# A recommendation tower with three cross layers on one core: rows gathered in smaller groups, replicas copied within SBUF, products placed elsewhere in a step

## The chip, the cores and the metric

The kernel runs on one core of a Trainium2 chip. The metric is the device time of the core in microseconds (us). The median of 3 runs of the kernel before is 813.69 us (810.33 to 814.65).

## What is computed

For each of B = 512 examples, 39 table rows of 16 floats are looked up and stacked to e[b, j, d]. Three cross layers and a small network follow, all in float32:

```python
def _cin_layer(X0, Xi, W, b):                  # H = 128
    Wr = W.reshape(H, F0_, Fi)
    return jnp.einsum('hjk,bjd,bkd->bhd', Wr, X0, Xi) + b[None, :, None]
e = jnp.stack([tbl_f[ids[:, f]] for f in range(39)], axis=1)
Xi = X0 = e
for W, b in Ws:                                # three layers
    Xi = _cin_layer(X0, Xi, W, b)
    res.append(Xi.sum(axis=2))
h = jnp.concatenate([jnp.concatenate(res, axis=1), dense_ctx], axis=1)
h = jnp.maximum(h @ W_top1 + b_top1, 0.0)      # 400 -> 512
h = jnp.maximum(h @ W_top2 + b_top2, 0.0)      # 512 -> 256
y = h @ W_top3
```

## The kernel before, in words

**Units.** The 512 x 16 pairs (b, d) are the columns. A step s is 32 examples or 512 columns (16 steps), a tile t is 128 columns (4 tiles a step, 64 in all), a chunk c is 128 examples (4 steps). A bank k is one PSUM bank of the second layer: 4 fields of 128 outputs, 10 banks to a tile, the last with 3 fields. The position `at` of a bank in its step runs from 0 to 39.

**Rows.** GpSimd (POOL) gathers the rows of a chunk with one indirect DMA for each field, 128 rows each (L255), into `emb`, which has room for two chunks. Chunks 0 and 1 are gathered ahead of tile 0, chunks 2 and 3 between the adds of tiles 0 to 31. TensorE turns a chunk in four parts (`turn_emb`, L304), ScalarE copies each part to `x0_sb` (`copy_emb`, L555; fields as partitions), and SyncE (SP) stores it to a scratch tensor in DRAM, 39 rows (L213) and then the first 19 rows once more behind them (L214), so that any run of 39 rows from row 0 to 19 exists.

**First layer.** By its symmetry the layer needs only products of field j with field j + i for i = 0 to 19. Three shifts of 39 rows fill 117 partitions. SP loads for each step 8 tensors `rep` of up to 117 rows of 2 KB from the scratch (`load_rep`, L223): one with row 0's run three times and seven with the shifts. VectorE (DVE) makes 7 products from them (`l0_products`, L486) into a ring of 6, and TensorE (PE) multiplies each with weights (`l0_product`, L322) into one bank `acc0`. ScalarE (ACT) and DVE split the sum into a head and a tail (L571, L492) for the second layer.

**Second layer.** For each bank PE runs three matmuls (L338 to L340) into one of 4 banks `y_ps`. ACT takes banks 2, 5 and 8 (L605), DVE the seven others (L510, L513, L516): each field's 128 outputs are scaled by x0 of that field and collected in `prod`. Only 4 banks lie between PE and its readers. When DVE has ended a tile, POOL adds up its lanes (`add_up`, L265 to L272), which DVE and ACT wait for two tiles later.

**Third layer.** PE multiplies the added tile with a block form of x0 (`g_product`, L347; the blocks are made by ACT, L578), ACT copies it to `g_sum` (L590), and 39 matmuls for each half of the examples (L354) end it. The top network follows the last tile.

**Order.** Each engine's order is written out by hand. In a step, DVE makes the next step's products at `DVE_L0` = 0, 3, 7, 10, 14, 17, 21, PE uses them at `PE_L0` = 3, 6, 10, 13, 17, 20, 24. PE turns a chunk's rows in tiles 1 to 4 of the chunk ahead, and the scalars `x0_p` in tiles 6 to 9 (`turn_x0p`, L313), each after bank 8. Ahead of tile 0, PE turns the weights (L299), ACT copies them (L548), and the weights are loaded on SP's queue with everything else; PE and ACT start when all constants have landed.

Of the kernel before, what the change touches and what calls it, by code (L numbers as in the profile page):

```python
# [30 lines left out]
ROWS_X0 = NF + ND - 1  # L31

# [21 lines left out]
PE_TURN = 8  # L54
EMB_TILE, X0P_TILE = 1, 6
# [16 lines left out]
PROD = ACT_PER_TILE + LANES  # L72

# [7 lines left out]
def build(nc, dense_ctx, ids, tables, w_top1, b_top1, w_top2, b_top2, w_top3, w0, b0, w1, b1, w2, b2,  # L81
          ident_in, mask_in, out):
    ctx = ExitStack()
    with ctx:
# [8 lines left out]

        x0_dram = nc.dram_tensor("x0_scratch", [ROWS_X0, B * D], F32).ap()
# [49 lines left out]
        ld_idx = sem("ld_idx")  # L144
        gathered = [sem(f"gathered{c}") for c in range(CH)]
        first_stored, x0_stored = sem("first_stored"), sem("x0_stored")
        ld_rep = [sem("ld_rep_even"), sem("ld_rep_odd")]
# [41 lines left out]
        def x0_scalar(t, j):  # L189
            return x0_p[:, (t // TPC) % 2, t % TPC, j:j + 1]  # L190
# [4 lines left out]
        def _(sp):  # L195
            sp.dma_start(idx[:], ids.rearrange("(c p) f -> p c f", p=P)).then_inc(ld_idx, 16)
            sp.dma_start(ident[:], ident_in).then_inc(ld_const, 16)
# [13 lines left out]
            def store_x0(c, cols, semaphore):  # L211
                dst = slice(c * (P * D) + cols.start, c * (P * D) + cols.stop)
                sp.dma_start(x0_dram[0:NF, dst], x0_sb[0:NF, cols]).then_inc(semaphore, 16)  # L213
                sp.dma_start(x0_dram[NF:ROWS_X0, dst], x0_sb[0:ROWS_X0 - NF, cols]).then_inc(semaphore, 16)  # L214

            def load_rep(s):
                for t in range(1 + NT0):
                    first = DPT * max(t - 1, 0)
                    n = min(DPT, ND - first)
                    rows = x0_dram[first:first + NF, s * N:(s + 1) * N]  # L220
                    src = bass.AP(tensor=rows.tensor, offset=rows.offset, dep_tracking_offset=rows.dep_tracking_offset,
                                  ap=[[B * D if t > 0 else 0, n], [B * D, NF], [1, N]])
                    sp.dma_start(rep[0:n * NF, s % 2, t], src).then_inc(ld_rep[s % 2], 16)  # L223

            sp.wait_ge(x0_made, 4)
            store_x0(0, slice(0, N), first_stored)
            sp.wait_ge(first_stored, 32)
            load_rep(0)
            store_x0(0, slice(N, P * D), x0_stored)
            sp.wait_ge(x0_stored, 32)  # L230
            load_rep(1)
            for s in range(2, STEPS):
                c = s // SPC
                if s % SPC == 0:

                    sp.wait_ge(x0_made, 4 * c + 4)
                    store_x0(c, slice(0, P * D), x0_stored)
                    sp.wait_ge(x0_stored, 32 * c + 32)

                sp.wait_ge(z_ready, NT0 * (s - 1))  # L240
                load_rep(s)
# [11 lines left out]
        def _(pool):  # L253
            def gather(c, f):
                pool.indirect_dma_start(  # L255
                    out=emb[:, c % 2, f, :], out_offset=None, in_=tables[f],
                    in_offset=bass.IndirectOffsetOnAxis(ap=idx[:, c, f:f + 1].bitcast(U32), axis=0)
                ).then_inc(gathered[c], 16)
# [15 lines left out]
            pool.wait_ge(ld_idx, 16)  # L274
            for c in range(2):
                for f in range(NF):
                    gather(c, f)
            for t in range(TILES):
                c, i = divmod(t, TPC)
                add_up(t)  # L280
                if c + 2 < CH:
                    if i == 0:
                        pool.wait_ge(emb_turned, 4 * c + 4)
                    for f in range(NF * i // TPC, NF * (i + 1) // TPC):
                        gather(c + 2, f)

        @block.tensor
        def _(pe):
# [18 lines left out]
            def turn_x0p(c, part):
                if part == 0:
                    pe.wait_ge(x0_made, 4 * c + 4)
                wait(pe, x0p_made, 4 * c + part)  # L310
                for m in range(TPS):
                    g = part * TPS + m
                    mm = pe.transpose(turn_x0[:, m * P:(m + 1) * P], x0_sb[:, g * P:(g + 1) * P], ident[:])  # L313
                mm.then_inc(x0_turned, 1)
# [44 lines left out]
            pe.wait_ge(ld_const, 16 * 6)  # L359
            pe.wait_ge(w0_staged, 2 * ND - 1)  # L360
            for g in range(len(turns)):
                if g == W0_TURNS:
                    pe.wait_ge(ld_w1, 16)
                if g == W0_TURNS + W_TURNS:
                    pe.wait_ge(ld_w2, 16)
                turn_weights(g)
            pe.wait_ge(w_copied, len(turns))
            pe.wait_ge(w_tailed, W_TURNS)
            pe.wait_ge(gathered[0], 16 * NF)
            for part in range(4):  # L370
                turn_emb(0, part, y_ps[part])
            for t in range(NT0):
                l0_product(0, t)
            for part in range(SPC):
                turn_x0p(0, part)

            for t in range(TILES):
                c, i = divmod(t, TPC)
                s, g = divmod(t, TPS)
                for k in range(BANKS):  # L380
                    at = g * BANKS + k
                    y_bank(t, k)
                    if s + 1 < STEPS and at in PE_L0:
                        l0_product(s + 1, PE_L0.index(at))
                    if k == PE_G and t >= G_LAG:
                        g_product(t - G_LAG)
                    if k == PE_TURN and c + 1 < CH:
                        if 0 <= i - EMB_TILE < 4:
                            part = i - EMB_TILE
                            if part == 0:  # L390
                                pe.wait_ge(gathered[c + 1], 16 * NF)
                                pe.wait_ge(x0p_made, 4 * c + 4)
                            pe.wait_ge(x0_made, 4 * (c + 1) + part)
                            turn_emb(c + 1, part, turn_x0)
                        if 0 <= i - X0P_TILE < 4:
                            turn_x0p(c + 1, i - X0P_TILE)
# [45 lines left out]
        def _(dve):  # L442
            nc.vector.memset(x0_sb[:], 0.0).then_inc(consts_made, 1)

# [11 lines left out]
            dve.wait_ge(ld_const, 16 * 6)  # L456
# [66 lines left out]
            for t in range(TILES):  # L523
                s, g = divmod(t, TPS)
                for k in range(BANKS):
                    at = g * BANKS + k
                    if k in DVE_BANKS:
                        y_bank(t, k)
                    if s + 1 < STEPS:
                        if at in DVE_L0:  # L530
                            l0_products(s + 1, DVE_L0.index(at))
                        if at == DVE_X1T:
                            x1_tails(s + 1)
                        if at == DVE_Z0:
                            sum_x1(s + 1)
# [4 lines left out]
        def _(act):  # L540
            act.wait_ge(ld_const, 16 * 6)
# [10 lines left out]
            def copy_emb(c, part, bank):  # L552
                act.wait_ge(emb_turned, c * 4 + part + 1)
                dst, src = x0_parts(bank, part)
                nc.scalar.activation(dst, src, ACT.Copy).then_inc(x0_made, 1)  # L555

            def copy_x0p(c, part):
# [50 lines left out]
            for g in range(len(turns)):  # L608
                copy_turned(g)
# [74 lines left out]
```

## Time and profile before

| | us |
|---|---|
| median of 3 runs (lowest, highest) | 813.69 (810.33, 814.65) |
| the profiled execution, its own time | 810.06 |
| its span, first to last instruction | 808.2 |
| PE busy | 680.8 (84%) |
| DVE busy | 606.8 (75%) |
| ACT busy | 343.7 (43%) |
| POOL busy | 441.0 (55%) |
| mean granted TensorE clock | 0.951 of full |

Busy time counts instructions from start to end, and matmuls overlap, so PE's share is no measure of its peak. POOL's gathers count with the time that the engine needs to issue them. "Idle before" is the idle time of an engine ahead of an instruction, with the instruction that ended it.

### The profile page before, as it was taken

The page shows a single profiled execution, that of the slowest core. Times are in us where ns is not written, and L with a number is a line of the kernel's source. Part 1 is how long each engine was busy: PE and PEld are TensorE (multiplying, and loading weights), DVE is VectorE, ACT ScalarE, POOL GpSimd, SP SyncE. Part 2 cuts the span into 40 slices and gives each one's busy share as a digit, 9 for nine tenths or more (in the row PEclk, how much of TensorE's full clock was granted, in tenths as well). Part 3 has the DMA queues.
Part 4 walks back from the last instruction along what each step waited for, and adds up shares of the span by engine and source line. Part 5 has one row for each costly group of instructions (what it writes and reads, how often), then busy time and mean ns, then how long its engine had stood idle before and what let it go on. Part 6 is the DMA issues. An engine that isn't in the chain of part 4 may idle for free.

```text
span 808.2 us, 9798 instructions
## 1 busy us (share of the span) xinstructions
PE 680.8 (84%) x2697; PEld 482.4 (60%) x2697; DVE 606.8 (75%) x1934; ACT 343.7 (43%) x1041; POOL 441.0 (55%) x416
## 2 busy tenths in 40 slices
PE   0610427999999999999999999999999999999998
PEld 0510114666676767676666786666666666667673
DVE  2300216999999999999999829999999999999700
ACT  0610012554544445545454515554555444456402
POOL 6777702676767676676767424444444444545600
PEclk9955677999999999999999999999999999999999
DMA  8114321221121212221212111010101012000000
GB/s 304 11 12 66 64 74 73 66 78 43 58 41 56 46 51 47 73 49 48 50 46 54 41 38 55 26 73 21 71 24 74 22 74 77 1 0 1 0 1 0
DMA packets 24592, 40.69 MB, mean 50 GB/s; under 512 B 5847, under 2 KB 9111, under 8 KB 24108
## 3 DMA queue, kind: packets, MB, share of 16 engines
q1 hardware_dynamic: 19546, 38.79, 13.4%
q0 software_dynamic: 4992, 1.29, 4.0%
q8 instruction: 21, 0.34, 0.2%
q14 instruction: 33, 0.27, 0.1%
HBM read 38.16 MB, written 1.90 MB: 50 GB/s over the span
## 4 chain that ended last, share of the span: by engine, by line
PE 52%; DVE 30%; DMA 5%; POOL 4%; issue 4%; SPq 4%; ACT 0%; DVEq 0%
DVE prod L516 15%; PE acc L322 11%; DVE z_ring L486 11%; PE y_ps L338 10%; PE y_ps L340 9%; PE y_ps L339 9%; POOL emb L255 4%; PE z_ps L354 4%; SPq L223 4%; PE g_ps L347 4%; DMA x_scratch<-x_sb 2%; PE y_ps L412 2%; DMA rep<-x_scratch 2%; DVE prod L510 1%; DVE prod L513 1%
## 5 line engine op out<-in xcount | busy, mean ns | idle before, releaser
L516 DVE SCALAR_TENSOR_TENSOR prod<-y_ps,x_p,prod 128x128 f32<-128x128 f32 x1600 | 437.4, 341 | 51.2 <-PE y_ps L340 47.8
L605 ACT ACTIVATE prod<-y_ps,x_p 128x128 f32<-128x128 f32 x768 | 219.6, 369 | 328.6 <-PE y_ps L340 328.5
L338 PE MATMUL y_ps<-w_head,x_head 128*128 128x512 f32 (+1 forms) x640 | 309.8, 484 | 1.1
L265 POOL TENSOR_TENSOR prod<-prod 128x896 f32<-128x896 f32 x64 | 135.8, 2121 | 266.8 <-DVE prod L516 266.3
L339 PE MATMUL y_ps<-w_tail,x_head 128*128 128x512 f32 (+1 forms) x640 | 249.1, 389 | 0.0
L340 PE MATMUL y_ps<-w_head,x_tail 128*128 128x512 f32 (+1 forms) x640 | 249.0, 389 | 0.0
L322 PE MATMUL acc<-z_ring,w_tiles 117*128 117x512 f32 (+1 forms) x224 | 122.0, 631 | 81.4 <-DVE z_ring L486 80.7
L255 POOL DMA_INDIRECT emb<-in_tbl,idx x156 | 150.2, 963 | 45.0 <-issue 38.2
L486 DVE TENSOR_TENSOR z_ring<-rep 117x512 f32<-117x512 f32 (+1 forms) x112 | 122.4, 1097 | 53.0 <-DMA rep<-x_scratch 53.0
L338 PEld LDWEIGHTS y_ps<-w_head,x_head 128*128 128x128 f32 x640 | 120.6, 188 | 60.3 <-DVE prod L516 39.6
L339 PEld LDWEIGHTS y_ps<-w_tail,x_head 128*128 128x128 f32 x640 | 121.1, 189 | 42.1 <-issue 21.6
L340 PEld LDWEIGHTS y_ps<-w_head,x_tail 128*128 128x128 f32 x640 | 120.6, 188 | 26.6
L322 PEld LDWEIGHTS acc<-z_ring,w_tiles 117*128 117x128 f32 (+1 forms) x224 | 38.9, 193 | 112.7 <-DVE z_ring L486 105.2
L267 POOL TENSOR_TENSOR prod<-prod 128x384 f32<-128x384 f32 x64 | 74.0, 1157 | 5.0
L578 ACT ACTIVATE x_blk<-x_p,mask 128x156 f32<-128x156 f32 x128 | 68.1, 591 | 0.0
L269 POOL TENSOR_TENSOR prod<-prod 128x256 f32<-128x256 f32 x64 | 51.6, 806 | 5.0
L347 PE MATMUL g_ps<-x_blk,x_p 128*128 128x320 f32 x128 | 44.9, 432 | 0.0
L590 ACT ACTIVATE g_sum<-g_ps 128x320 f32<-128x320 f32 x64 | 29.7, 464 | 18.7 <-PE g_ps L347 17.2
L354 PE MATMUL z_ps<-g_sum,w_tiles 128*128 128x256 f32 x156 | 35.2, 380 | 0.5 <-ACT g_sum L590 0.5
L354 PEld LDWEIGHTS z_ps<-g_sum,w_tiles 128*128 128x128 f32 x156 | 29.4, 190 | 6.0 <-ACT g_sum L590 1.0
L272 POOL TENSOR_TENSOR x_p<-prod 128x128 f32<-128x128 f32 x64 | 29.3, 457 | 5.0
L347 PEld LDWEIGHTS g_ps<-x_blk,x_p 128*128 128x128 f32 x128 | 24.1, 188 | 11.5 <-issue 7.2
(53 smaller groups left out, 235.2 us busy)
## 6 DMA issues: line engine op xcount, KB each, us to landing
rep<-x_scratch SPq DMA_DIRECT2D x112, 234.0 KB
g_sum<-in_L_rec_W SPq DMA_DIRECT2D x2, 2496.0 KB, 13.7
emb<-in_tbl,idx POOLq DMA_INDIRECT x156, 3.6
rep<-x_scratch SPq DMA_DIRECT2D x16, 156.0 KB
x_scratch<-x_sb SPq DMA_DIRECT2D x3, 312.0 KB
rep<-in_W_top SPq DMA_DIRECT2D x1, 768.0 KB, 4.7
z_ring<-in_L_rec_W SPq DMA_DIRECT2D x1, 760.5 KB, 4.5
rep<-in_W_top SPq DMA_DIRECT2D x1, 512.0 KB, 5.4
```

The source lines that it names most:

```text
L255: pool.indirect_dma_start(out=emb[:, c % 2, f, :], out_offset=None, in_=tables[f], in_offset=bass.IndirectOffsetOnAxis(ap=idx[:, c, f:f + ...
L265: nc.gpsimd.tensor_tensor(buf[:, 0:7], buf[:, 0:7], buf[:, 7:14], ALU.add).then_inc(pool_done, 1)
L267: nc.gpsimd.tensor_tensor(buf[:, 0:3], buf[:, 0:3], buf[:, 3:6], ALU.add).then_inc(pool_done, 1)
L322: mm = pe.matmul(acc0[:], w0_tiles[0:r, t], z_ring[0:r, n % Z_RING], start=t == 0, stop=t == NT0 - 1)
L338: pe.matmul(dst, head, wh, start=True, stop=False)
L339: pe.matmul(dst, head, wt, start=False, stop=False)
L340: pe.matmul(dst, tail, wh, start=False, stop=True).then_inc(y_ready, 1)
L347: pe.matmul(g_ps[:, 0:NG * GB], x2_p[:, t % X2_RING], x0_blk[:, s % 2, g].rearrange("p j b -> p (j b)"), start=True, stop=True).then_inc(g ...
L354: mm = pe.matmul(z2_ps[:, half * HALF_B:(half + 1) * HALF_B], w2_tiles[:, j], g_sum[:, j, :], start=j == 0, stop=j == NF - 1)
L486: nc.vector.tensor_tensor(z_ring[0:r, n % Z_RING], rep[0:r, s % 2, 0], rep[0:r, s % 2, 1 + t], ALU.mult).then_inc(z_ready, 1)
L516: nc.vector.scalar_tensor_tensor(lane, src, x0_scalar(t, j), lane, ALU.mult, ALU.add).then_inc(dve_done, 1)
L605: nc.scalar.activation(prod[:, t % 2, i], y_ps[(t * BANKS + k) % SLOTS][:, m * H:(m + 1) * H], ACT.Copy, scale=x0_scalar(t, j)).then_inc(a ...
```

## The change

- Gathers go in 7 groups of (chunk, first row, end row, tiles): two of 32 rows ahead of tile 0, one of 64 rows in tiles 0 to 4, two of 64 in tiles 5 to 11 and 12 to 17, two of 128 in tiles 18 to 27 and 30 to 41. That makes 273 gathers for 156. A group's gathers follow the adds of the tile they are spread to.
- The first 19 fields of a group are copied behind its 39 by ACT (`wrap`), so one turn gives all 58 rows. Fields are turned per step: 16 transposes of 32 rows, then one copy, then 4 transposes for the scalars, at banks 2 and 6 of tile `EMB_TILE[s]`.
- The scratch in DRAM is gone. A step's replicas are 23 copies of 39 rows of 2 KB from `x0_sb` to `rep`, within SBUF, on SP's queue; for steps 0 and 1 ACT's queue issues 11 of them. Each replica has its own semaphore.
- The products of the next step stand at other positions, with a later list while step 0 or 1 runs.
- The loads of identity, W1 and W2 are issued by ACT; the turn of step 0 stands between the turns of W1 and W2; PE waits for the identity only.

```diff
-PE_L0 = (3, 6, 10, 13, 17, 20, 24)
-DVE_L0 = (0, 3, 7, 10, 14, 17, 21)
-ACT_X1 = 25
-DVE_X1T, DVE_Z0 = 29, 33
+GATHERS = [(0, 0, 32, None), (0, 32, 64, None), (0, 64, 128, range(0, 5)), (1, 0, 64, range(5, 12)),
+           (1, 64, 128, range(12, 18)), (2, 0, 128, range(18, 28)), (3, 0, 128, range(30, 42))]
+EMB_TILE = {1: 1, 2: 5, 3: 8, 4: 12, 5: 15, 6: 18, 7: 21, 8: 28, 9: 31, 10: 34, 11: 38, 12: 42, 13: 45, 14: 49, 15: 53}
+EMB_AT, X0P_AT = 2, 6
+DVE_L0 = (15, 16, 17, 18, 25, 26, 27)
+PE_L0 = (18, 19, 21, 22, 28, 29, 30)
+ACT_X1, DVE_X1T, DVE_Z0 = 32, 34, 36
+LATE = (0, 1)
+DVE_L0_LATE = (27, 28, 29, 30, 31, 33, 34)
+PE_L0_LATE = (30, 31, 32, 33, 34, 35, 36)
+ACT_X1_LATE, DVE_X1T_LATE, DVE_Z0_LATE = 38, 39, 39
...
+        def load_rep(eng, s, t):
+
+            first = DPT * max(t - 1, 0)
+            for i in range(min(DPT, ND - first)):
+                row = first + i if t > 0 else 0
+                eng.dma_start(rep[i * NF:(i + 1) * NF, s % 2, t], x0_sb[row:row + NF, s % 2]).then_inc(ld_rep[s % 2][t], 16)
...
+            for s in range(STEPS):
+                sp.wait_ge(x0_made, s + 1)
+
+                wait(sp, z_ready, NT0 * (s - 1))
+                for t in range(0, 1 + NT0, 2 if s < 2 else 1):
+                    load_rep(sp, s, t)
...
             for t in range(TILES):
                 add_up(t)
+                for g, first, last in gathers_at(t):
+                    c, _, r1, _ = GATHERS[g]
+                    if first == 0 and c >= 2:
+
+                        pool.wait_ge(emb_turned, SPC * (c - 2) + r1 // BS)
+                    for f in range(first, last):
+                        gather(g, f)
...
+            def turn_emb(s):
+                c, r = s // SPC, s % SPC * BS
+                g = group_of(s)
+                pe.wait_ge(gathered_hi[g], 16 * (NF - WRAP))
+                pe.wait_ge(wrapped, g + 1)
+                wait(pe, x0p_made, s)
+                for d in range(D):
+                    mm = pe.transpose(turn_x0[0:ROWS_X0, d * BS:(d + 1) * BS], emb[r:r + BS, c % 2, :, d],
+                                      ident[r:r + BS, r:r + BS])
                 mm.then_inc(emb_turned, 1)
...
+            def copy_emb(s):
+                act.wait_ge(emb_turned, s + 1)
+
+                wait(act, z_ready, NT0 * (s - 1))
+                wait(act, x0_turned, s - 1)
+                nc.scalar.activation(x0_sb[:, s % 2].rearrange("j (b d) -> j d b", d=D),
+                                     turn_x0[0:ROWS_X0, :].rearrange("j (d b) -> j d b", d=D), ACT.Copy).then_inc(x0_made, 1)
```

## Rows read from the trace of the kernel before

**Rows 1.** Windows: us, busy and (instructions) per engine, granted clock, DMA share, GB/s

```profile
107.00:109.90 2.90, 0.04 (x1) 0.00 (x0) 0.00 (x0) 1.31 (x5) 0.00 (x0) 1.00 0.20 74
109.90:126.30 16.40, 0.00 (x0) 0.00 (x0) 0.69 (x2) 0.00 (x0) 0.00 (x0) 0.50 0.20 73
126.30:130.30 4.00, 3.95 (x7) 2.49 (x8) 3.22 (x13) 0.00 (x0) 0.00 (x0) 0.50 0.20 74
204.00:733.60 529.60, 504.33 (x1999) 360.18 (x1998) 483.38 (x1522) 259.63 (x812) 297.00 (x270) 1.00 0.16 46
```

**Rows 2.** The chain of waits ahead of the steady part: start, us, what

```profile
50.90 2.37 DMA emb<-in_tbl,idx
...
58.52 3.73 DMA x_scratch<-x_sb
...
110.61 14.97 DMA rep<-x_scratch
```

**Rows 3.** Timeline of SP's queue: start, us, instructions

```profile
58.08 0.39 SPq L213 DMA_DIRECT2D x_scratch<-x_sb  x1
...
62.26 17.05 SPq L223 DMA_DIRECT2D rep<-x_scratch  x8
```

**Rows 4.** Timeline of DVE: first product of tiles 0, 8, 60, 61 and 62

```profile
104.98 0.35 DVE L510 SCALAR_TENSOR_TENSOR prod<-y_ps,x_p,b_rows 128x128 f32<-128x128 f32 x1 [2.35 <-PE y_ps L340]
...
204.01 0.34 DVE L510 SCALAR_TENSOR_TENSOR prod<-y_ps,x_p,b_rows 128x128 f32<-128x128 f32 x1
...
733.64 0.35 DVE L510 SCALAR_TENSOR_TENSOR prod<-y_ps,x_p,b_rows 128x128 f32<-128x128 f32 x1
...
740.81 0.34 DVE L510 SCALAR_TENSOR_TENSOR prod<-y_ps,x_p,b_rows 128x128 f32<-128x128 f32 x1
...
748.16 0.34 DVE L510 SCALAR_TENSOR_TENSOR prod<-y_ps,x_p,b_rows 128x128 f32<-128x128 f32 x1
```

**Rows 5.** Groups: busy us, mean ns, idle before; the last from ACT's timeline (start, us)

```profile
L354 PE MATMUL z_ps<-g_sum,w_tiles 128*128 128x256 f32 x156 | 35.2, 380 | 0.5 <-ACT g_sum L590 0.5
...
L555 ACT ACTIVATE x_sb<-turn_x 39x512 f32<-39x512 f32 x12 | 12.9, 1076 | 0.0
...
L486 DVE TENSOR_TENSOR z_ring<-rep 117x512 f32<-117x512 f32 (+1 forms) x112 | 122.4, 1097 | 53.0 <-DMA rep<-x_scratch 53.0
...
32.06 5.12 ACT L548 ACTIVATE w_tiles<-y_ps 128x512 f32<-128x512 f32 x10 [0.22 <-PE y_ps L299]
```

**Rows 6.** Timeline of POOL and DVE in tile 12, and POOL in tile 7

```profile
243.85 2.11 POOL L265 TENSOR_TENSOR prod<-prod 128x896 f32<-128x896 f32 x1 [1.31 <-DVE prod L516]
...
244.65 1.86 DVE L486 TENSOR_TENSOR z_ring<-rep 117x512 f32<-117x512 f32 x1
...
195.95 2.12 POOL L265 TENSOR_TENSOR prod<-prod 128x896 f32<-128x896 f32 x1 [3.05 <-DVE prod L516]
...
200.04 0.46 POOL L272 TENSOR_TENSOR x_p<-prod 128x128 f32<-128x128 f32 x1
```

**Rows 7.** Line L486 (ns min/median/max), and PE's waits from 140 to 760 us

```profile
L486 DVE TENSOR_TENSOR z_ring<-rep x112: 673/762/1877, 91.6 to 718.1; 117x512 f32<-117x512 f32 x96, 78x512 f32<-78x512 f32 x16
...
PE acc L322 <- DVE z_ring L486: 25.7, 36, 1.2
```

**Rows 8.** The chain in the steady part: pieces of two and of four instructions of PE

```profile
447.75 0.86 PE acc L322 x2
...
143.97 0.44 PE turn_x L304 x4
```

**Rows 9.** POOL's lines: ns min/median/max, and the wait between gathers (us, times, longest)

```profile
L255 POOL DMA_INDIRECT emb<-in_tbl,idx x156: 940/944/1237, 3.2 to 449.6; - x156
...
POOL emb L255 <- issue: 38.2, 128, 0.3
...
L265 POOL TENSOR_TENSOR prod<-prod x64: 2095/2122/2177, 135.7 to 763.5; 128x896 f32<-128x896 f32 x64
...
L272 POOL TENSOR_TENSOR x_p<-prod x64: 452/458/467, 140.1 to 767.7; 128x128 f32<-128x128 f32 x64
```

More of the change, by code:

```diff
@@ L31 @@
 ROWS_X0 = NF + ND - 1
+WRAP = ND - 1
 JPB = 4
@@ L72, with group_of, gathers_at @@
 PROD = ACT_PER_TILE + LANES
+def group_of(s):
+    c, r = s // SPC, s % SPC * BS
+    return next(g for g, (gc, r0, r1, _) in enumerate(GATHERS) if gc == c and r0 <= r < r1)
+def gathers_at(t):
+    for g, (_, _, _, tiles) in enumerate(GATHERS):
+        if tiles is not None and t in tiles:
+            i = t - tiles.start
+            yield g, NF * i // len(tiles), NF * (i + 1) // len(tiles)
 def wait(eng, sem, value):
@@ L143, in build @@
                                                            sem("ld_top"), sem("ld_dense"))
[L144 to L147, printed above, removed]
+        ld_idx0, ld_idx = sem("ld_idx0"), sem("ld_idx")
+        ld_ident = sem("ld_ident")
+        gathered_lo = [sem(f"gathered_lo{g}") for g in range(len(GATHERS))]
+        gathered_hi = [sem(f"gathered_hi{g}") for g in range(len(GATHERS))]
+        wrapped = sem("wrapped")
+        ld_rep = [[sem(f"ld_rep{q}_{t}") for t in range(1 + NT0)] for q in range(2)]
         out_stored = sem("out_stored")
@@ L195, in _, with load_idx @@
         def _(sp):
-            sp.dma_start(idx[:], ids.rearrange("(c p) f -> p c f", p=P)).then_inc(ld_idx, 16)
-            sp.dma_start(ident[:], ident_in).then_inc(ld_const, 16)
+            def load_idx(g):
+                c, r0, r1, _ = GATHERS[g]
+                sp.dma_start(idx[0:r1 - r0, g], ids[c * P + r0:c * P + r1]).then_inc(ld_idx0 if g == 0 else ld_idx, 16)
+            load_idx(0)
+            sp.dma_start(w0_raw, w0).then_inc(ld_w0, 16)
+            for g in range(1, len(GATHERS)):
+                load_idx(g)
+            sp.dma_start(b1_rows[:], b1.unsqueeze(0).to_broadcast([P, H])).then_inc(ld_const, 16)
             sp.dma_start(mask[:], mask_in).then_inc(ld_const, 16)
@@ L209, in _ @@
                 sp.dma_start(bias_top[:, t:t + 1], b_.rearrange("(p o) -> p o", o=1)).then_inc(ld_dense, 16)
[L211 to L241, printed above, removed]
+            for s in range(STEPS):
[3 more added lines that the diff above has]
+                    load_rep(sp, s, t)
             sp.wait_ge(z_ready, NT0 * (STEPS - 1))
@@ L253, in _, with gather @@
         def _(pool):
-            def gather(c, f):
+            def gather(g, f):
+                c, r0, r1, _ = GATHERS[g]
                 pool.indirect_dma_start(
-                    out=emb[:, c % 2, f, :], out_offset=None, in_=tables[f],
-                    in_offset=bass.IndirectOffsetOnAxis(ap=idx[:, c, f:f + 1].bitcast(U32), axis=0)
-                ).then_inc(gathered[c], 16)
+                    out=emb[r0:r1, c % 2, f, :], out_offset=None, in_=tables[f],
+                    in_offset=bass.IndirectOffsetOnAxis(ap=idx[0:r1 - r0, g, f:f + 1].bitcast(U32), axis=0)
+                ).then_inc((gathered_lo if f < WRAP else gathered_hi)[g], 16)
             def add_up(t):
@@ L272, in add_up @@
                 nc.gpsimd.tensor_tensor(x2_p[:, t % X2_RING], buf[:, 0], buf[:, 2], ALU.add).then_inc(x2_made, 1)
[L274 to L277, printed above, removed]
+            pool.wait_ge(ld_idx0, 16)
+            for g, (_, _, _, tiles) in enumerate(GATHERS):
+                if g == 1:
+                    pool.wait_ge(ld_idx, 16 * (len(GATHERS) - 1))
+                if tiles is None:
+                    for f in range(NF):
+                        gather(g, f)
             for t in range(TILES):
-                c, i = divmod(t, TPC)
                 add_up(t)
[L281 to L285, printed above, removed]
+                for g, first, last in gathers_at(t):
[3 more added lines that the diff above has]
+                    for f in range(first, last):
+                        gather(g, f)
         @block.tensor
@@ L300, in turn_weights, with turn_x0p @@
                 mm.then_inc(w_turned, 1)
-            def turn_emb(c, part, bank):
-                for m in range(4):
-                    mm = pe.transpose(bank[0:NF, m * P:(m + 1) * P], emb[:, c % 2, :, 4 * part + m], ident[:])
-                mm.then_inc(emb_turned, 1)
[L307 to L313, printed above, removed]
+            def turn_emb(s):
+                c, r = s // SPC, s % SPC * BS
+                g = group_of(s)
[5 more added lines that the diff above has]
+                                      ident[r:r + BS, r:r + BS])
+                mm.then_inc(emb_turned, 1)
+            def turn_x0p(s):
+                pe.wait_ge(x0_made, s + 1)
+                for g in range(TPS):
+                    mm = pe.transpose(turn_x0[:, g * NF:(g + 1) * NF], x0_sb[0:NF, s % 2, g * P:(g + 1) * P],
+                                      ident[0:NF, 0:NF])
                 mm.then_inc(x0_turned, 1)
@@ L364, in _ @@
                 if g == W0_TURNS + W_TURNS:
+                    turn_emb(0)
                     pe.wait_ge(ld_w2, 16)
                 turn_weights(g)
+            turn_x0p(0)
+            for t in range(NT0):
+                l0_product(0, t)
             pe.wait_ge(w_copied, len(turns))
             pe.wait_ge(w_tailed, W_TURNS)
[L369 to L375, printed above, removed]
             for t in range(TILES):
-                c, i = divmod(t, TPC)
                 s, g = divmod(t, TPS)
@@ L382, in _ @@
                     y_bank(t, k)
-                    if s + 1 < STEPS and at in PE_L0:
-                        l0_product(s + 1, PE_L0.index(at))
+                    l0_at = PE_L0_LATE if s in LATE else PE_L0
+                    if s + 1 < STEPS and at in l0_at:
+                        l0_product(s + 1, l0_at.index(at))
                     if k == PE_G and t >= G_LAG:
                         g_product(t - G_LAG)
[L387 to L396, printed above, removed]
+                    for s_, tile in EMB_TILE.items():
+                        if tile == t and k == EMB_AT:
+                            turn_emb(s_)
+                        if tile == t and k == X0P_AT:
+                            turn_x0p(s_)
                     first = (t * BANKS + k - L2_FIRST) * L2_PER_BANK
@@ L550, in copy_turned, with wrap, copy_x0p @@
                                      ACT.Copy).then_inc(w_copied, 1)
[L552 to L557, printed above, removed]
-                act.wait_ge(x0_turned, c * SPC + part + 1)
-                if part == 0 and c >= 2:
-                    act.wait_ge(dve_done, DVE_PER_TILE * TPC * (c - 1))
-                    act.wait_ge(act_done, ACT_PER_TILE * TPC * (c - 1))
-                nc.scalar.activation(x0_p[:, c % 2, part * TPS:(part + 1) * TPS, :],
-                                     turn_x0[:].rearrange("p (g j) -> p g j", g=TPS)[:, :, 0:NF],
+            def wrap(g):
+                c, r0, r1, _ = GATHERS[g]
+                act.wait_ge(gathered_lo[g], 16 * WRAP)
+                nc.scalar.activation(emb[r0:r1, c % 2, NF:ROWS_X0], emb[r0:r1, c % 2, 0:WRAP], ACT.Copy).then_inc(wrapped, 1)
+            def copy_emb(s):
[4 more added lines that the diff above has]
+                                     turn_x0[0:ROWS_X0, :].rearrange("j (d b) -> j d b", d=D), ACT.Copy).then_inc(x0_made, 1)
+            def copy_x0p(s):
+                act.wait_ge(x0_turned, s + 1)
+                wait(act, dve_done, DVE_PER_TILE * TPS * (s - 2))
+                wait(act, act_done, ACT_PER_TILE * TPS * (s - 2))
+                wait(act, blk_made, s - 2)
+                nc.scalar.activation(x0_p[:, s % 3].rearrange("p g j -> p (g j)"), turn_x0[:, 0:TPS * NF],
                                      ACT.Copy).then_inc(x0p_made, 1)
@@ L608, in _ @@
             for g in range(len(turns)):
+                if g == W0_TURNS + W_TURNS:
+                    wrap(0)
+                    copy_emb(0)
+                    act.wait_ge(x0_made, 1)
+                    for t in range(1, 1 + NT0, 2):
+                        load_rep(act, 0, t)
                 copy_turned(g)
-            act.wait_ge(consts_made, 1)
-            for part in (0, 2):
-                copy_emb(0, part, y_ps[part])
+            copy_x0p(0)
+            act.wait_ge(ld_const, 16 * 5)
             x1_heads(0)
-            for part in range(SPC):
-                copy_x0p(0, part)
             for t in range(TILES):
-                c, i = divmod(t, TPC)
                 s, g = divmod(t, TPS)
@@ L625, in _ @@
                     y_bank(t, k)
-                    if s + 1 < STEPS and g * BANKS + k == ACT_X1:
+                    if s + 1 < STEPS and g * BANKS + k == (ACT_X1_LATE if s in LATE else ACT_X1):
                         x1_heads(s + 1)
+                    for s_, tile in EMB_TILE.items():
+                        if tile == t and k == ACT_BANKS[0]:
+                            copy_emb(s_)
+                            if s_ == 1:
+                                act.wait_ge(x0_made, 2)
+                                for r in range(1, 1 + NT0, 2):
+                                    load_rep(act, 1, r)
+                        if tile == t and k == ACT_BANKS[-1]:
+                            copy_x0p(s_)
+                        if tile == t + 1 and k == ACT_BANKS[-1] and group_of(s_) > group_of(s_ - 1):
+                            wrap(group_of(s_))
                     if g < 2:
```

59 lines of the change are left out of this document (21 added, 38 removed).

## The prediction

> **What bounds the kernel now.** I read the chain of waits first, then windows, then the timelines. Two parts differ.
>
> Ahead of the steady part the chain is transfers and POOL. 39 gathers of chunk 0 end at 50.9 us and land 2.37 us later; the turned rows go to the scratch in 3.73 us; 8 replica loads follow; DVE starts tile 0 at 105.0, and everything stops again until the second step's replicas land at 110.61 + 14.97 = 125.6 [rows 2, 4]. The first 8 loads hold SP's queue for 17.05 us [rows 3]. In the window of that last wait PE is idle and the DMA share is 0.20 of 16 engines [rows 1].
>
> In the steady part DVE starts tile 8 at 204.01 and tile 60 at 733.64: 529.6 us for 13 steps, in which PE is busy for 504.3 and DVE for 483.4 [rows 1, 4]. The third layer's first half lies in it, 35.2/2 = 17.6 us of PE [rows 5], of which some 17 show. That leaves 512.6/13 = 39.4 us a step. Tiles 61 and 62, with no products beside them, follow each other by 7.35 us [rows 4]. So PE's own need per step is 4 x 7.35 = 29.4, plus 7 first-layer matmul pairs of 0.86 = 6.0, to 6.3 with their gaps, plus a chunk's 32 turns at 0.44/4 = 0.11 us over 4 steps = 0.9 [rows 8]: 36.6. The missing 2.8 us come from a coupling. A product made while POOL adds takes 1.86 us beside POOL's 2.11 us add, where the shortest takes 0.673 [rows 6, 7], and PE waited 25.7 us in 36 waits for products [rows 7], with only 4 banks of slack.
>
> **The change, part by part.**
>
> Price of a gather. This decides most, and no row shows one of fewer than 128 rows. One of 128 costs 0.944 us plus a gap of 38.2/128 = 0.30 = 1.25 [rows 9]. Bounds: the gap is paid by every instruction; the rest may shrink with the rows in full (0.30 + 0.944/4 = 0.54 for 32 rows, 0.78 for 64) or not at all (1.25). The nearest rows that show how POOL time goes with size are its adds: 896 columns take 2122 ns and 128 take 458 [rows 9], so 2.17 ns a column and 0.18 us fixed. With 0.18 fixed and 0.76 in proportion a gather costs 0.30 + 0.18 + 0.19 = 0.67 for 32 rows and 0.86 for 64. I take these.
>
> What is known against it: the Trainium skill, page "DMA: Bandwidth & Descriptors", section on the anatomy of a DMA on the gpsimd path, says that descriptor generation is small and that many descriptors can be emitted before their cost shows. By that rule the gather keeps its 1.25 us and the sum is the slow rival's below.
>
> Replica copies. A step has 23 copies of 39 rows in place of 8 loads. The row of the same shape is the store of 39 rows, issued in 0.39 us and landed with its companion after 3.73 us [rows 2, 3]; I take 0.44 an issue, so 23 last 10.1 us on one queue and 5.3 on two. The other end is the rate of before in steady windows, 74 GB/s [rows 1]: 78 KB in 1.08 us, so 25 us a step. In the steady part the lead is 1.3 tiles or 12 us before the first product and 24 us before the fifth, so at 0.44 these copies cost nothing; at 1.08 they cost some 35 us in all (a rival).
>
> By the Trainium skill, page "DMA: Bandwidth & Descriptors", section on why a DMA increments its semaphore by 16, a DMA uses the largest number of engines up to 16 that divides both outermost counts. The 0.20 DMA share before fits 3 of 16 for its outermost 3, and 39 would get 13: by the rule the copies are bound by issue, by the old rate they are the 35 us.
>
> Start. Group 0 ends at 3.2 + 39 x 0.67 = 29.3 and lands at 31.7; W1 is turned by then, since even before, where the first turn waited for all constants, W2's copies began at 32.06 and took 5.12 us [rows 5]. The turn (16 short transposes at half clock) takes 2.6, ACT's copy 1.1 [rows 5]: 35.5. ACT issues 11 copies (5 us) and then copies W2 for 5.1, PE's first layer takes 6.3, head and tail 1.5: tile 0 starts at 54, where the kernel before has 105. Group 1 ends at 55.5 and lands at 58, before tile 1's bank 2 at 63. Then POOL is the bound. Its adds take 200.50 - 195.95 = 4.55 a tile [rows 6], and tiles 0 to 4 carry 39 gathers, 8 a tile: 4.6 + 6.9 = 11.5 a tile. From the end of tile 0 at 62.5 five tiles of it end at 120.5, and the last gather lands at 123. PE stands at bank 2 of tile 5 until then. The rest of step 1, with its seven products late in tiles 6 and 7 and the head and tail right at the step's end, takes 31.5: tile 8 starts at 154.5, **49.5 us earlier** than at 204.0.
>
> Steady step. The products move to banks 5 to 8 and 5 to 7 of tiles, when POOL's adds are over by 4.55 us after a tile's start: against the mean of 1.097 us a product [rows 5] DVE gets back 7 x 0.42 = 3 us a step and no longer binds (at most 29.4 + 7 x 0.67 + 1.4 for the tail and the sum = 35.5). PE needs 29.4 + 6.3 plus 20 turns per step: with 32 columns each between 0.08 (an estimate, as the load of weights stays) and 0.11 [rows 8], so 1.6 to 2.2. That is 37.3 to 37.9; I take 37.7, for 13 steps 13 x 1.7 = **22 us less**. Nothing lost at the floor would be 37.3 (27 less), the upper end is 39.4 (none).
>
> The seams. Steps 4, 8 and 12 begin a group whose last gathers stand in the tile just ahead (11, 27, 41), step 6 as well (17). POOL issues those only after the adds of that tile, which start when DVE has ended it, and PE asks for them after bank 2 of the next tile, some 0.9 us later. So PE, and with it every engine, waits 0.2 + 4.7 + n gathers + 2.4 - 0.3 - 0.9 = 6.1 + n gathers: at tile 12 n = 6, 11.3; at tile 18 n = 7, 12.1, plus a backlog, since tiles 12 to 17 load POOL with 4.7 + 6.5 x 0.86 = 10.3 where a tile lasts 9.4, so 4.5 more; at tiles 28 and 42 n = 4 at 1.25, 11.1 each. Together **50 us more**. The kernel before has 1.8 tiles between the two and no such wait. The queue behind PE's wait is the whole second layer. In such a gap the clock falls: it went from 1.00 to 0.50 (2.4 to 1.2 GHz) about 3 us after PE stopped and rose 4 us after it resumed [rows 1], so each costs 2 us of half speed: 8 more.
>
> After tile 60 nothing changes (74.6 us).
>
> Sum against the profiled execution's own 810.06 us (span 808.2): 810.1 - 49.5 - 22 + 50 + 8 = 796.6. That execution was 3.6 us under the median of the runs, so I add 3.6: **800 us**, 1.7% less.
>
> **The rivals.**
>
> A. The gather's price hardly depends on its rows (slower). Then 78 gathers ahead of the adds end at 100.7, and the sixth tile's bank 2 waits until 174: tile 8 starts at 205.5, as before. Tile 12 waits 6.1 + 7.5 and 13.4 of backlog, tile 18 6.1 + 8.8 and 17, so with the two others 81. Sum 810.1 + 1.5 - 22 + 81 + 8 + 3.6 = 882. Halfway (0.89 and 1.01) the start gives 36.5 and the seams cost 62: 825. Even at 813.7 lies at 0.80 us for 32 rows; above it this rival decides. For: a fixed part of an indirect DMA that the adds can't show. Against: 0.944 us is long for a mere dispatch beside POOL's add of 128 columns in 0.458. The other bound (0.54 and 0.78) gives 788.
>
> B. The seams cost little (faster): if the last gathers were in by the time PE asks, only landings of 2.4 us stay: 800 - 40 - 8 = 752. Against it stands the order of POOL's program, for it the chance that DVE, which has time to spare, ends its tiles before PE's turn comes.
>
> C. The copies run at the old rate: 14 at the start, 6 in step 1, 5 at each of three seams: 835.
>
> D. The change doesn't do what it says: POOL's work, which is late in tiles 0 to 18, falls on the products again, or products bunched in four banks hold PE as long as the old ones did. The step stays at 39.4: 822.
>
> **How the numbers follow.** Chances: forecast with gathers below 0.80 us 0.48, A from 0.80 us on 0.27, B 0.10, C 0.07, D 0.08. A measurement of this kernel tells 0.5% from no change. Of the forecast's own range, 775 (both ends of the gather and the step, with no fall of the clock) to 814, about 0.05 lies within 0.5%, and some of A and D do too. Faster 0.57, same 0.08, slower 0.35. The range for 8 in 10 goes from B's 752 to 850, inside A.
>
> **What would show it.** In the changed trace: the mean of a 32-row and a 64-row gather (0.37 and 0.56 us without the gap); tile 0 near 54 and tile 8 near 154; products near 0.7 us; four waits of PE for gathered rows, of 11 to 17 us, at tiles 12, 18, 28 and 42, and one at tile 5; 37.7 us a step between them; SP issues of 0.4 us. Wrong would be the forecast if the gathers of 32 rows took over 0.5 us busy, if those waits were missing, or if DVE waited for replicas.

## The result, and the profile after

The changed kernel takes 881.1 us (median of 4 runs, 880.4 to 882.1) where the kernel before takes 813.4: ratio 1.084, 95% interval 1.081 to 1.087. It is slower by 8%, where 800 us were forecast, and the time is outside the range. The profiled execution has a span of 878.5 us.

First the gathers: from the page, then from GpSimd's (POOL's) groups in a window with gathers of 32 rows only (0 to 52 us), and in one with gathers of 64 rows only (250 to 340 us). Columns are as in [rows 5].

```profile
L261 POOL DMA_INDIRECT emb<-in_tbl,idx x273 | 257.6, 943 | 79.0 <-issue 64.2
```

```profile
L261 POOL DMA_INDIRECT emb<-in_tbl,idx x42 | 36.9, 878 | 14.8 <-issue 12.5 <-DMA idx<-in_ids 2.3
...
L261 POOL DMA_INDIRECT emb<-in_tbl,idx x41 | 38.4, 937 | 11.6 <-issue 9.1 <-DVE prod L518 1.2 <-DVE prod L512 0.3
```

A gather of 32 rows keeps POOL for 0.88 us and the same gap of 12.5/42 = 0.30 us behind it: 1.18 where one of 128 rows took 1.25 [rows 9]. The forecast had 0.67. So a quarter of the rows saves 5% of the price, and 273 gathers cost POOL some 117 x 1.2 = 140 us more than 156 (an estimate from this price). The 937 ns for 64 rows are a mean beside VectorE's (DVE's) work; single ones of them took 0.90 us.

Next, every wait of TensorE (PE) for gathered rows, in its timeline (in brackets the idle time ahead), and its sum from the waits:

```profile
49.84 1.06 PE L319 MATMUL turn_x<-ident,emb 32*58 32x32 f32 x16 [22.92 <-DMA emb<-in_tbl,idx]
...
96.12 1.06 PE L319 MATMUL turn_x<-ident,emb 32*58 32x32 f32 x16 [8.77 <-DMA emb<-in_tbl,idx]
...
173.26 1.06 PE L319 MATMUL turn_x<-ident,emb 32*58 32x32 f32 x16 [24.16 <-DMA emb<-in_tbl,idx]
...
267.31 1.06 PE L319 MATMUL turn_x<-ident,emb 32*58 32x32 f32 x16 [18.50 <-DMA emb<-in_tbl,idx]
...
355.18 1.06 PE L319 MATMUL turn_x<-ident,emb 32*58 32x32 f32 x16 [21.19 <-DMA emb<-in_tbl,idx]
...
466.33 1.06 PE L319 MATMUL turn_x<-ident,emb 32*58 32x32 f32 x16 [14.21 <-DMA emb<-in_tbl,idx]
...
626.46 1.05 PE L319 MATMUL turn_x<-ident,emb 32*58 32x32 f32 x16 [9.25 <-DMA emb<-in_tbl,idx]
```

```profile
PE turn_x L319 <- DMA emb<-in_tbl,idx: 119.0, 7, 24.2
```

They are the waits ahead of steps 0, 1, 2, 4, 6, 8 and 12, each the first that needs a new group. The last four are the seams of the prediction. How one comes about shows in POOL's timeline around tile 28, whose rows PE gets at 466.3:

```profile
454.56 0.94 POOL L261 DMA_INDIRECT emb<-in_tbl,idx  x1 [0.30 <-issue]
455.52 2.08 POOL L271 TENSOR_TENSOR prod<-prod 128x896 f32<-128x896 f32 x1
457.68 0.99 POOL L273 TENSOR_TENSOR prod<-prod 128x384 f32<-128x384 f32 x1
458.75 0.72 POOL L275 TENSOR_TENSOR prod<-prod 128x256 f32<-128x256 f32 x1
459.55 0.45 POOL L278 TENSOR_TENSOR x_p<-prod 128x128 f32<-128x128 f32 x1
460.15 0.96 POOL L261 DMA_INDIRECT emb<-in_tbl,idx  x1
...
463.90 0.94 POOL L261 DMA_INDIRECT emb<-in_tbl,idx  x1 [0.30 <-issue]
```

Four adds, then four gathers, and PE has stood since 452. The first line adds something that the forecast had only for tile 18: POOL is behind here too. It still gathers for tile 26 until 455.5, and only then starts the adds of tile 27.

The frame of the whole, from DVE's timeline, are the first products of tiles 0, 8, 48, 52, 56 and 60 ([rows 4] for before), and then of tile 48 in the kernel before:

```profile
77.63 0.35 DVE L512 SCALAR_TENSOR_TENSOR prod<-y_ps,x_p,b_rows 128x128 f32<-128x128 f32 x1 [0.53 <-PE y_ps L354]
...
208.48 0.35 DVE L512 SCALAR_TENSOR_TENSOR prod<-y_ps,x_p,b_rows 128x128 f32<-128x128 f32 x1 [1.00 <-PE y_ps L354]
...
684.31 0.34 DVE L512 SCALAR_TENSOR_TENSOR prod<-y_ps,x_p,b_rows 128x128 f32<-128x128 f32 x1
...
722.08 0.34 DVE L512 SCALAR_TENSOR_TENSOR prod<-y_ps,x_p,b_rows 128x128 f32<-128x128 f32 x1
...
759.85 0.34 DVE L512 SCALAR_TENSOR_TENSOR prod<-y_ps,x_p,b_rows 128x128 f32<-128x128 f32 x1
...
795.93 0.35 DVE L512 SCALAR_TENSOR_TENSOR prod<-y_ps,x_p,b_rows 128x128 f32<-128x128 f32 x1
```

```profile
616.24 0.34 DVE L510 SCALAR_TENSOR_TENSOR prod<-y_ps,x_p,b_rows 128x128 f32<-128x128 f32 x1
```

Tile 0 starts 27 us earlier than before, yet tile 8 starts 4.5 us later. From tile 8 to 60 it takes 587.5 us in place of 529.6. But the last three steps of that stretch, after all gathers, take 37.8, 37.8 and 36.1 us. The last of them turns no rows. The kernel before turns none in any of these three and takes (733.64 - 616.24)/3 = 39.1 each. So the other positions and the new path save 3.0 us a step without turns, and the 20 turns take 1.7 of it back where they are made. The mean product fell from 1097 ns [rows 5] to:

```profile
L486 DVE TENSOR_TENSOR z_ring<-rep 117x512 f32<-117x512 f32 (+1 forms) x112 | 85.7, 776 | 37.7 <-DMA rep<-x_sb 34.9
```

Last, two things that the forecast had too cheap or not at all: the issue of a replica copy (first its line's ns min/median/max, then from ScalarE's (ACT's) timeline the 11 issues of step 0, then PE's wait for ACT in tile 1), and the tail (windows as in [rows 1]).

```profile
L217 SPq DMA_DIRECT2D rep<-x_sb x346: 743/743/1742, 52.0 to 749.9; - x173
L217 ACTq DMA_DIRECT2D rep<-x_sb x22: 777/813/1796, 52.0 to 108.5; - x22
```

```profile
51.99 11.36 ACTq L217 DMA_DIRECT2D rep<-x_sb  x11
...
111.27 0.69 PE L352 MATMUL y_ps<-w_head,x_head 128*128 128x384 f32 x1 [7.17 <-ACT prod L617]
```

```profile
795.90:828.50 32.60, 31.78 (x135) 24.18 (x134) 29.18 (x110) 19.42 (x62) 19.95 (x18) 1.00 0.00 1
828.50:845.60 17.10, 16.57 (x23) 6.38 (x23) 0.00 (x0) 0.85 (x2) 1.77 (x3) 0.50 0.00 0
845.60:878.50 32.90, 30.66 (x106) 19.26 (x105) 0.00 (x0) 5.40 (x8) 0.00 (x0) 1.00 0.00 1
```

### The profile page after: what moved, and what is told of

It is laid out like the page before. It is cut to its first block, busy times and chain, and to the rows that moved or that the text cites. A ratio compares the mean times of both kernels' runs of the same rounds, so it can differ in the third digit from the quotient of the medians.

```text
span 878.5 us, 10688 instructions
## 1 busy us (share of the span) xinstructions
PE 704.2 (80%) x2889; PEld 510.5 (58%) x2889; DVE 569.9 (65%) x1931; ACT 348.8 (40%) x1050; POOL 542.0 (62%) x533
## 4 chain that ended last, share of the span: by engine, by line
PE 61%; POOL 17%; DVE 11%; issue 7%; DMA 2%; ACTq 1%; ACT 1%; DVEq 0%; POOLq 0%
PE y_ps L352 14%; PE y_ps L354 12%; PE y_ps L353 12%; POOL emb L261 12%; PE acc L336 9%; DVE prod L518 7%; PE z_ps L368 4%; PE g_ps L361 3%; POOL prod L271 2%; PE y_ps L418 2%; DMA emb<-in_tbl,idx 2%; PE turn_x L319 2%; DVE z_ring L486 1%; ACTq L217 1%; POOL prod L273 1%
## 5 line engine op out<-in xcount | busy, mean ns | idle before, releaser
L352 PE MATMUL y_ps<-w_head,x_head 128*128 128x512 f32 (+1 forms) x640 | 314.7, 492 | 21.7 <-DVE prod L518 8.4
L261 POOL DMA_INDIRECT emb<-in_tbl,idx x273 | 257.6, 943 | 79.0 <-issue 64.2
L354 PE MATMUL y_ps<-w_head,x_tail 128*128 128x512 f32 (+1 forms) x640 | 256.6, 401 | 0.0
L353 PE MATMUL y_ps<-w_tail,x_head 128*128 128x512 f32 (+1 forms) x640 | 255.9, 400 | 0.0
L336 PE MATMUL acc<-z_ring,w_tiles 117*128 117x512 f32 (+1 forms) x224 | 114.6, 597 | 2.0 <-DVE z_ring L486 2.0
L319 PE MATMUL turn_x<-ident,emb 32*58 32x32 f32 x256 | 16.5, 224 | 119.0 <-DMA emb<-in_tbl,idx 119.0
L486 DVE TENSOR_TENSOR z_ring<-rep 117x512 f32<-117x512 f32 (+1 forms) x112 | 85.7, 776 | 37.7 <-DMA rep<-x_sb 34.9
L319 PEld LDWEIGHTS turn_x<-ident,emb 32*58 32x58 f32 x256 | 14.6, 142 | 126.9 <-DMA emb<-in_tbl,idx 122.6
L273 POOL TENSOR_TENSOR prod<-prod 128x384 f32<-128x384 f32 x64 | 66.7, 1043 | 5.0
L567 ACT ACTIVATE x_sb<-turn_x 58x512 f32<-58x512 f32 x16 | 16.8, 1048 | 120.8 <-PE turn_x L319 120.8
L368 PE MATMUL z_ps<-g_sum,w_tiles 128*128 128x256 f32 x156 | 37.2, 395 | 0.5 <-ACT g_sum L602 0.5
```

Source lines behind the costliest of these rows:

```text
L261: pool.indirect_dma_start(out=emb[r0:r1, c % 2, f, :], out_offset=None, in_=tables[f], in_offset=bass.IndirectOffsetOnAxis(ap=idx[0:r1 - r ...
L273: nc.gpsimd.tensor_tensor(buf[:, 0:3], buf[:, 0:3], buf[:, 3:6], ALU.add).then_inc(pool_done, 1)
L336: mm = pe.matmul(acc0[:], w0_tiles[0:r, t], z_ring[0:r, n % Z_RING], start=t == 0, stop=t == NT0 - 1)
L352: pe.matmul(dst, head, wh, start=True, stop=False)
L353: pe.matmul(dst, head, wt, start=False, stop=False)
L354: pe.matmul(dst, tail, wh, start=False, stop=True).then_inc(y_ready, 1)
```

## The experiments

Theory 1: a gather costs about 1.2 us whatever its rows, so the count of gathers and their place behind POOL's adds made the kernel late. Rivals: the design of one turn and 23 copies for each step costs the time, or the seams cost nothing without a backlog.

**e1, 128-row groups.** The edit undoes two things at once: the small groups, and the tile ranges that let a group end just ahead of its use.

```diff
+GATHERS = [(0, 0, 128, None), (1, 0, 128, range(0, 10)), (2, 0, 128, range(11, 25)), (3, 0, 128, range(27, 40))]
```

> The changed kernel with the gathers back at 128 rows each (156 in place of 273), chunk 0 ahead of tile 0, the others in tiles 0 to 9, 11 to 24 and 27 to 39, so that no group ends in the tile just ahead of its use. Theory 1 (a gather costs about 1.2 us whatever its rows, and POOL's count of gathers is what made the kernel late): tile 0 starts some 3 us later than in the changed kernel (near 80), no wait of PE at tiles 1, 5, 12, 18, 28 and 42, tile 8 near 172, steps of 37 to 38 us; 765 to 785 us in all, faster than both. Rival (turning per step and 23 copies a step are what costs): the kernel stays above 813 us, with DVE waiting for replicas. Rival (gathers of fewer rows are cheaper on the engines that move them, so the 128-row groups come in later): tile 0 later than 85.

Measured: 766.9 us, ratio to before 0.944 (0.938 to 0.950). Tile 0 starts at 81.8, tile 8 at 173.7, the steady step is 37.8. PE's waits are these:

```profile
PE turn_x L318 <- DMA emb<-in_tbl,idx: 26.6, 1, 26.6
PE y_ps L308 <- DVE z_ring L457: 16.8, 1, 16.8
PE y_ps L308 <- ACT w_tiles L552: 9.9, 1, 9.9
PE y_ps L351 <- ACT prod L616: 9.7, 1, 9.7
```

The one wait for gathers left is ahead of tile 0; the six others are gone, and one of 9.7 us for ACT in tile 1 stays, which I had not expected. Undoing the grouping and its ranges takes back 114 us: with the rest of the change the kernel is 46 us faster than before. The stretch from tile 8 to 60 in the changed kernel and in e1 (windows as in [rows 1]):

```profile
208.50:795.90 587.40, 515.04 (x2187) 379.11 (x2187) 450.06 (x1521) 266.65 (x824) 371.82 (x353) 0.94 0.17 45
173.70:681.20 507.50, 504.12 (x2187) 372.87 (x2187) 443.47 (x1522) 266.87 (x823) 319.54 (x298) 1.00 0.19 52
```

The changed kernel is 80 us longer here. 63 of them are the four seam waits. In most of the other 17 the same 2187 matmuls take longer: PE is busy for 10.9 us more, at a granted clock of 0.94 in place of 1.00. Theory 1 holds, the rival of the design falls. How much of the 114 belongs to the price and how much to the ranges, e1 alone doesn't tell; e3 and e4 bear on it.

**e2, the kernel before with the new positions alone.**

```diff
-PE_L0 = (3, 6, 10, 13, 17, 20, 24)
-DVE_L0 = (0, 3, 7, 10, 14, 17, 21)
+PE_L0 = (18, 19, 21, 22, 28, 29, 30)
+DVE_L0 = (15, 16, 17, 18, 25, 26, 27)
...
+ACT_X1 = 32
+DVE_X1T, DVE_Z0 = 34, 36
```

> The kernel before with nothing changed but the positions of the next step's products (DVE at 15 to 18 and 25 to 27, PE at 18 to 30, head, tail and sum behind them). Theory (a product beside POOL's adds takes 1.1 us in the mean and 0.67 alone, and PE waits on it): mean product near 0.7 us, steps of 37.0 to 37.6 us in place of 39.4, and some 10 us of the wait ahead of step 1 covered: 765 to 778 us. Rival (bunched products hold PE as much as contended ones did): steps stay at 39 or more, 800 us or above.

Measured: 767.0 us, ratio 0.944 (0.938 to 0.950). From DVE's groups by shape, the products:

```profile
L486 DVE TENSOR_TENSOR z_ring<-rep 117x512 f32<-117x512 f32 x96 | 64.8, 691 | 44.3 <-DMA rep<-x_scratch 44.3
L486 DVE TENSOR_TENSOR z_ring<-rep 78x512 f32<-78x512 f32 x16 | 10.8, 677 | 0.0
```

The mean is 0.69 us. Steps take 36.0 to 37.2 us (leaving out the one with the third layer's half), a little under what I expected, and the wait ahead of step 1 is 10.0 us where it was 19.3. PE's waits for products in the later steps, 25.7 us in [rows 7], are gone. Four lines of positions alone give what e1 gives with the positions and the new path together. e1 starts tile 8 17.7 us earlier than e2 (173.7 for 191.5), then takes 15.1 us longer to tile 60, in steps with 20 turns each, and 3.0 us longer behind it. So the new path, as e1 has it, added nothing to the positions in sum.

**e3, two groups one tile earlier** (the last two groups of the changed kernel).

```diff
-           (1, 64, 128, range(12, 18)), (2, 0, 128, range(18, 28)), (3, 0, 128, range(30, 42))]
+           (1, 64, 128, range(12, 18)), (2, 0, 128, range(18, 27)), (3, 0, 128, range(30, 41))]
```

> The changed kernel with the last two groups (chunks 2 and 3) ending one tile earlier, in tiles 18 to 26 and 30 to 40; nothing else. Theory (the wait at tiles 28 and 42 comes from gathers that stand behind the adds of the tile just ahead): the waits of 14.2 and 9.3 us there shrink to 5 or less and to 0, and with the clock's fall 15 to 25 us go: 857 to 867 us. Rival (POOL is behind in general, and the gathers come as late either way): no change, 878 to 884 us.

Measured: 868.2 us, 13 less than the changed kernel and 1 us above the band. The waits at tiles 28 and 42 fell from 14.2 and 9.3 to 6.3 and 2.5 us, somewhat short of what I expected. Their place behind the adds of the tile just ahead made most of these two waits. What stays at tile 28 is a backlog of POOL, which now has the same gathers in nine tiles: its last gather ends at 458.5 us, 1.5 us before PE's turn begins at 460.0.

**e4, a third of the gathers.** The changed kernel gathers only every third field; the other 26 fields' rows stay zero.

```diff
             def gather(g, f):
+                if f % 3:
+                    return
```

> The changed kernel with only every third field gathered (13 gathers of a group in place of 39); the other fields' rows are left at zero, by one memset at the start. Theory 1 (count of gathers times a fixed price): POOL has no backlog; tile 0 starts near 50, tile 5 waits little, and at tiles 12, 18, 28 and 42 only the order is left: 2 gathers behind the adds, waits of 6 to 9 us each; 735 to 755 us. Rival (the waits at those tiles are all price and no order): no waits there, 700 to 720 us. Rival (the time lies elsewhere than in gathers): above 800 us.

Measured: 775.9 us, 105 less than the changed kernel, but 21 above the upper end of the band. PE's largest waits:

```profile
PE turn_x L324 <- DMA emb<-in_tbl,idx: 31.0, 5, 7.4
PE y_ps L314 <- DVE z_ring L463: 17.1, 1, 17.1
PE y_ps L314 <- ACT w_tiles L558: 11.6, 1, 11.6
PE y_ps L357 <- ACT prod L622: 9.7, 1, 9.7
```

At tiles 5, 12, 18, 28 and 42 it still waits 7.0, 7.4, 5.7, 6.3 and 4.7 us with 2 or 3 gathers behind the adds. The seams have a part that is order and not price. Of the 21 us the last two rows explain some 16: ACT's issues ahead of tile 0 (tile 0 at 56.7, not 50) and the 9.7 us in tile 1. The clock has a part as well: from tile 8 to 60 it was 0.96 in the mean, and PE was busy for 515.8 us where e1 has 504.1.

**e5 and e6, ACT's issues.** e5 is e1 with step 1's copies all on SyncE's (SP's) queue; e6 also turns W2 ahead of step 0's rows.

```diff
-                for t in range(0, 1 + NT0, 2 if s < 2 else 1):
+                for t in range(0, 1 + NT0, 2 if s < 1 else 1):
...
-                            if s_ == 1:
-                                act.wait_ge(x0_made, 2)
-                                for r in range(1, 1 + NT0, 2):
-                                    load_rep(act, 1, r)
```

> The kernel with 128-row gathers (e1), and step 1's 11 copies on ACT's queue moved to SP's. Theory (an issue of a 39-row copy holds its queue for 0.74 to 1.05 us, so ACT can't serve its banks for 11.6 us in tile 1, and PE stands for 9.7 us and then works at half clock): that wait of PE goes, 8 to 13 us less than e1: 754 to 759 us. Rival (step 1's replicas then come late, 23 on one queue, and DVE waits at the products instead): 763 us or more.

```diff
                 if g == W0_TURNS + W_TURNS:
-                    turn_emb(0)
                     pe.wait_ge(ld_w2, 16)
                 turn_weights(g)
+            turn_emb(0)
...
-                if g == W0_TURNS + W_TURNS:
-                    wrap(0)
-                    copy_emb(0)
-                    act.wait_ge(x0_made, 1)
-                    for t in range(1, 1 + NT0, 2):
-                        load_rep(act, 0, t)
                 copy_turned(g)
+            wrap(0)
+            copy_emb(0)
+            act.wait_ge(x0_made, 1)
+            for t in range(1, 1 + NT0, 2):
+                load_rep(act, 0, t)
```

> e5 with W2 turned and copied ahead of step 0's rows, while the gathers are under way. Theory (ACT copies W2 after its 11.7 us of issues, and the first layer waits for it): tile 0 starts 5 to 8 us earlier than the 81.8 of e1: 747 to 753 us. Rival (the first layer waits for the last replicas): tile 0 within 2 us of e1, 754 to 759 us.

Measured: e5 757.5 us, 9.4 less than e1; the wait for ACT in tile 1 is gone and no other wait of PE took its place. e6 751.2 us, 6.2 less again; tile 0 starts at 75.1, 6.6 us earlier than in e1. Both in their bands.

**e7, the late positions for step 0 alone.**

```diff
-LATE = (0, 1)
+LATE = (0,)
...
-EMB_TILE = {1: 1, 2: 5, 3: 8,
+EMB_TILE = {1: 1, 2: 3, 3: 8,
```

> e6 with the late positions for step 0 alone, and step 2's rows turned in tile 3 in place of 5. Step 1 of e1 took 41.3 us where a later one takes 37.8 and 38.1, so 3 us less than e6: 744 to 750 us. Rival (the replicas of step 2 are late, or they collide with those of step 1 on SP's queue): DVE waits at the products of step 1, same time as e6 or more.

Measured: 737.9 us, ratio to before 0.907 (0.902 to 0.911). It beats both kernels. That is 13 us less than e6, where 3 were expected. Step 1 takes 36.4 us for 42.8, which with the neighbouring steps makes tile 8 start 7.9 us earlier (151.4 for 159.3); the other 5 us come after tile 60, where the granted clock was at 0.50 for about 7 us in e7 and for 17 in e6. So the edit itself is shown to give 8 us; the other 5 came with the clock, and no run tells why it differed there.

**e8, half of each copy.** e1 with copies of 39 rows of 1 KB; the other half of the replicas stays zero.

```diff
-eng.dma_start(rep[i * NF:(i + 1) * NF, s % 2, t], x0_sb[row:row + NF, s % 2])
+eng.dma_start(rep[i * NF:(i + 1) * NF, s % 2, t, 0:N // 2], x0_sb[row:row + NF, s % 2, 0:N // 2])
```

> e1 with each replica copy cut to half its columns (39 rows of 1 KB); the other half of the replicas is left at zero, by one memset at the start. Theory (a copy costs its queue the issue, not the transfer): SP's median issue stays at 0.74 us. Rival (the transfer sets the rate): it falls to 0.5 us or less. At the start, where two queues issue at once and a copy holds ACT for 1.06 us, the rival for the engines would show as a fall to 0.8 or less there alone.

Measured: 761.8 us, of a single run. From the copies' line (ns min/median/max), and then ACT's 11 issues of step 0 in e1 and in e8:

```profile
L217 SPq DMA_DIRECT2D rep<-x_sb x346: 743/743/1758, 55.1 to 631.3; - x173
L217 ACTq DMA_DIRECT2D rep<-x_sb x22: 777/779/1395, 55.0 to 98.8; - x22
```

```profile
55.04 11.71 ACTq L216 DMA_DIRECT2D rep<-x_sb  x11
...
55.03 9.50 ACTq L217 DMA_DIRECT2D rep<-x_sb  x11
```

SP's median stays at 743 ns with half the bytes: a copy of 39 rows costs SP's queue the issue. ACT's 11 issues, which run while SP issues too, fall from 1.06 to 0.86 us each in the mean, so there the bytes count as well, if by less than the 0.8 that I had named for it. Both kernels have 39 rows in a copy; what fewer rows would cost is not shown.

## Why the prediction was wrong

The forecast put the profiled execution at 796.6 us, and it took 880.4. Of the 84 us between them 54 lie ahead of tile 8 (154.5 forecast, 208.5 measured), 22 between tiles 8 and 60 (565.6 and 587.5), and 8 behind tile 60.

- **The step that failed is the price of a gather**: "With 0.18 fixed and 0.76 in proportion a gather costs 0.30 + 0.18 + 0.19 = 0.67 for 32 rows". It costs 1.18. POOL's adds work on their columns in proportion; its gathers don't work so on their rows. 0.88 us of 0.94 stay with a quarter of the rows. The choice between two ends far apart was made by rows of another kind of instruction. The rule of the Trainium skill, page "DMA: Bandwidth & Descriptors", section on the anatomy of a DMA on the gpsimd path, that many descriptors can be emitted before their cost shows, was weighed and not taken; the traces agree with it (878 ns for 32 rows, 944 for 128).
- **Rival A was the one that came**: step 2's rows at 174 forecast and 173.3 measured; tile 8 at 205.5 and 208.5. That its 882 meets the 881 to 1 us is luck. Its seams were to cost 81 us, and 8 more for the clock; they cost 18.5 + 21.2 + 14.2 + 9.3 = 63, and the stretch around them another 17, in good part the clock (see e1). Tile 8 was 3 us later than A had it, and the tail took 82.6 us in place of 74.6. The errors cancel.
- **The seams**, as mechanism, were right: e3 and e4 show them as order plus price. Tile 28 took 14.2 us for 11.1, as POOL was behind there too.
- **The steady step** was right: 37.7 forecast, 37.8 after the last gather; e2 shows the positions alone. The 20 turns cost 37.8 - 36.1 = 1.7 us a step, inside the 1.6 to 2.2.
- **The copy's issue was mis-sized**: "I take 0.44 an issue". It is 0.743 on SP alone and 1.03 on ACT beside SP, so ACT was held for 11.4 us and not 5. Tile 0 came 27.8 us after step 0's turn began, where 54 - 31.7 = 22.3 were forecast, and tile 1 had a wait of 7.2 us (9.7 in e1), for which the forecast had no term. e5 prices the issues in tile 1 at 9.4 us, and e6 their place ahead of W2's copies at 6.2 us. In the later steps the copies cost nothing, as forecast: in all the program PE waited 2.0 us for products. Rival C's rate of 1.08 us a copy was thus met only where two queues issue at once.
- **"After tile 60 nothing changes"** failed by 8 us: the clock was at 0.50 for 17.1 us there, and half of that is 8.6.

## What to carry to other kernels

Count the instructions of a queue before their bytes or rows: splitting a gather into smaller ones multiplies a nearly fixed price, on an engine (POOL) that has other work behind it. An engine that issues copies (ACT) can do nothing else meanwhile. A transfer that is issued after the last work of a tile can't be ready at the start of the next. And two engines that slow each other should be parted in time: moving seven products away from POOL's adds was worth 46 us by itself (37 of them between tiles 8 and 60), and the same move with a whole new path for the data was worth no more.

## What the runs showed of the hardware

A DMA of 39 rows within SBUF holds SP's queue for 743 ns with 2 KB and with 1 KB a row, where stores of 39 rows to DRAM had a median of 328 ns in the kernel before. In the changed kernel's tail the clock stood at 0.50 from 828.5 to 845.6 us while PE was busy for 16.6 of the 17.1 us with the top network's first matmuls and the third layer's; the kernel before kept 1.00 through the same work. The clock also fell in the middle of e5's steady part, in step 2, with PE busy throughout; that step took 40.8 us, where e1's took 38.1 (windows as in [rows 1], first e5, then e1):

```profile
164.40:205.20 40.80, 40.49 (x165) 29.67 (x165) 34.22 (x118) 20.59 (x64) 28.43 (x28) 0.92 0.19 49
173.70:211.80 38.10, 37.79 (x165) 27.82 (x165) 34.13 (x117) 20.69 (x64) 28.46 (x28) 1.00 0.20 52
```

No run here tells the cause of the longer issue, or of these falls of the clock.
